# Mixing-matrix splits spread over steps 2 to 7 of cross-attention, and the residual's bias added in eight slices

## What was changed

The residual's bias is added in eight slices of one token tile, one behind each of steps 1 to 7 and one behind step 14, and its row moves to memory of its own, so that VectorE no longer waits for it in step 0. The sums of the three mixing matrices are made behind steps 1, 3 and 5, and their halves are split one a step, in steps 2 to 7, ahead of the third key's eviction on ScalarE and the fourth's on VectorE. Steps 1 to 7 are written out on GpSimd, ScalarE and VectorE, and the loop over pairs of steps begins at step 8 there; TensorE's program is unchanged. Ahead of the first token tile's statistics after the steps VectorE waits for all eight slices.

```diff
+EARLY_STEPS = 8
...
+        bias_tile = xa.take([D], F32)
...
-        bias_tile = view(sm_off + 4 * KB, [D], F32)
...
+        def mixing_of(st):
+            return divmod(st - 2, 2) if 2 <= st < 8 else None
...  GpSimd
+            def add_bias(n):
+                g.tensor_tensor(x_tok[:, n], x_tok[:, n], bias_tile, ALU.add).then_inc(s["x_biased"], 1)
+
             step(0, prev=False)
+            last_keys(0, 0)
             pool.wait_ge(s["bias_done"], 1)
             pool.wait_ge(s["ln_out"], NT)
-            g.tensor_tensor(x_tok, x_tok, bias_tile.unsqueeze(1).broadcast_to((P, NT, D)), ALU.add
-                            ).then_inc(s["x_biased"], 1)
-            last_keys(0, 0)
-            weight_sums(0)
-            step(1)
-            weight_sums(1)
-            with pool.Fori(1, STEPS // 2 - 1) as k:
+            for st in range(1, EARLY_STEPS):
+                step(st)
+                add_bias(st - 1)
+                if st % 2 and st < 6:
+                    weight_sums(st // 2)
+            with pool.Fori(EARLY_STEPS // 2, STEPS // 2 - 1) as k:
                 for par in range(2):
                     step(k * 2 + par)
             step(STEPS - 2)
-            weight_sums(2)
+            add_bias(NT - 1)
             step(STEPS - 1)
...  ScalarE, in a step
+                if mixing is not None:
+                    mixing_weights_hi(*mixing)
                 k_hi(2)
                 k_hi(3)
-                if mixing is not None:
-                    mixing_weights_hi(mixing, 0)
...
-                if mixing is not None:
-                    mixing_weights_hi(mixing, 1)
                 v_hi(1)
...  VectorE, in a step
+                if mixing is not None:
+                    mixing_weights_lo(*mixing)
                 k_lo(3)
-                if mixing is not None:
-                    mixing_weights_lo(mixing, 0)
                 if prev:
                     attention_lo(0)
                 v_lo(0)
                 if prev:
                     attention_lo(1)
-                if mixing is not None:
-                    mixing_weights_lo(mixing, 1)
                 if cur:
                     if prev:
                         dve.wait_ge(s["last_f32"], st * 2)
                     else:
-                        dve.wait_ge(s["x_biased"], 1)
                         dve.wait_ge(s["vlast_stored"], 32)
...  VectorE, and ScalarE alike
             step(0, 0, prev=False)
-            step(1, 1, mixing=0)
-            with dve.Fori(1, STEPS // 2 - 1) as k:
+            for st in range(1, EARLY_STEPS):
+                step(st, st % 2, mixing=mixing_of(st))
+            with dve.Fori(EARLY_STEPS // 2, STEPS // 2 - 1) as k:
                 step(k * 2, 0)
                 step(k * 2 + 1, 1)
-            step(STEPS - 2, 0, mixing=1)
-            step(STEPS - 1, 1, nxt=False, mixing=2)
+            step(STEPS - 2, 0)
+            step(STEPS - 1, 1, nxt=False)
             step(STEPS, 0, cur=False, nxt=False)
...
+            dve.wait_ge(s["x_biased"], NT)
             for t in range(HT):
                 last = x1(t)
```

More of the change, by code:

```diff
@@ L685, in _ @@
             step(0, 0, 16, prev=False)
-            step(1, 1, 32, mixing=0)
-            with act.Fori(1, STEPS // 2 - 1) as k:
+            for st in range(1, EARLY_STEPS):
+                step(st, st % 2, (st + 1) // 2 * 16 + 16, mixing=mixing_of(st))
+            with act.Fori(EARLY_STEPS // 2, STEPS // 2 - 1) as k:
                 step(k * 2, 0, k * 16 + 16)
                 step(k * 2 + 1, 1, k * 16 + 32)
-            step(STEPS - 2, 0, STEPS // 2 * 16, mixing=1)
-            step(STEPS - 1, 1, 0, nxt=False, mixing=2)
+            step(STEPS - 2, 0, STEPS // 2 * 16)
+            step(STEPS - 1, 1, 0, nxt=False)
             step(STEPS, 0, 0, cur=False, nxt=False)
```

## What the kernel has to compute

```python
x = x + xattn(_layernorm(x), ctx_1024, ctx_1024, mask, Wq, bq, Wk, bk, Wv, bv, Wo, bo)   # ... @ Wo.T + bo
x = x + attn(_layernorm(x), Wq, bq, Wk, bk, Wv, bv)        # s = sum(bind(k, v)); unbind(s, q)
x = x + ffn(_layernorm(x), W1, W2, Wg, bg)                 # gelu(x @ W1[e]) @ W2[e], e = argmax of the gate
```

## Baseline

| | before |
|---|---|
| median of 3 runs | 878.66 us (877.78 to 878.94) |
| the profiled execution's own time | 880.63 us |
| its span in the profile | 878.7 us |
| busy: PE, DVE, ACT, POOL | 94%, 79%, 56%, 34% |
| mean granted TensorE clock | 0.977 of full speed |

### Profiler output for the unedited kernel

One profiled execution on the slowest core, in us unless ns is written; L12 is line 12 of the kernel. 1 busy time (PEld: TensorE's weight loads), 2 busy tenths in 40 slices (PEclk: granted clock), 3 DMA queues, 4 the chain that ended last, 5 costly groups with the idle time before them and its releaser, 6 DMA issues.

```text
span 878.7 us, 18573 instructions
## 1 busy us (share of the span) xinstructions
PE 823.2 (94%) x7168; PEld 563.3 (64%) x7168; DVE 691.4 (79%) x1069; ACT 495.3 (56%) x976; POOL 298.2 (34%) x322
## 2 busy tenths in 40 slices
PE   5979999999999999999998999997699999999994
PEld 2434555555555555555554844455599999999994
DVE  6967898888888878788887767788787797778850
ACT  3525546664556665556655603434587778777850
POOL 1365454433444423344443100003131422443222
PEclk9989999999999999999999999999599999999997
DMA  9431244322444322444213241111688988889811
GB/s 344 169 105 26 74 99 100 62 62 73 98 99 98 57 67 73 98 98 98 51 48 52 54 190 48 49 48 48 219 305 309 344 303 332 323 330 326 331 32 40
DMA packets 93150, 124.98 MB, mean 142 GB/s; under 512 B 75712, under 2 KB 78336, under 8 KB 81841
## 3 DMA queue, kind: packets, MB, share of 16 engines
q1 hardware_dynamic: 90528, 117.35, 42.3%
q0 software_dynamic: 2576, 7.02, 2.2%
HBM read 100.17 MB, written 6.88 MB: 122 GB/s over the span
## 4 chain that ended last, share of the span: by engine, by line
PE 75%; DVE 10%; ACT 6%; issue 5%; DMA 3%; POOL 1%; ACTq 0%; DVEq 0%; POOLq 0%
PE bank L1281 62%; PE bank L1598 10%; ACT arena L560 4%; DVE arena L793 3%; DVE arena L942 2%; DMA arena<-arena 2%; ACT arena L753 1%; DMA arena<-l_dram,arena 1%; DVE arena L808 1%; DVE arena L920 1%; PE bank L1560 1%; DVE arena L825 1%; DVE arena L926 1%; DMA arena<-in_x_t 0%; PE bank L1570 0%
## 5 line engine op out<-in xcount | busy, mean ns | idle before, releaser
L1281 PE MATMUL bank<-arena 128*128 128x512 f16 (+7 forms) x5296 | 684.6, 291 | 19.7 <-DMA arena<-arena 6.3
L1281 PEld LDWEIGHTS bank<-arena 128*128 128x128 f16 (+1 forms) x5296 | 430.4, 100 | 271.4 <-issue 14.3
L560 ACT ACTIVATE arena<-arena 128x256 f16<-128x256 f32 (+3 forms) x293 | 252.2, 905 | 19.5 <-DVE arena L937 7.5
L793 DVE SCALAR_TENSOR_TENSOR arena<-arena 128x2048 f16<-128x2048 f32 (+2 forms) x95 | 215.7, 2285 | 29.4 <-ACT arena L560 29.2
L560 ACT ACTIVATE arena<-bank 128x512 f16<-128x512 f32 (+2 forms) x319 | 134.6, 428 | 184.7 <-PE bank L1281 123.0
L793 DVE SCALAR_TENSOR_TENSOR arena<-bank,arena 128x512 f16<-128x512 f32 (+1 forms) x286 | 141.9, 505 | 55.2 <-ACT arena L560 50.6
L1598 PE MATMUL bank<-arena 128*128 128x160 f16 x1536 | 110.0, 233 | 0.6
L1598 PEld LDWEIGHTS bank<-arena 128*128 128x128 f16 x1536 | 106.1, 98 | 2.2 <-DVE arena L1217 1.8
L637 ACT ACTIVATE arena<-arena 128x257 f32<-128x257 f32 x128 | 63.5, 498 | 71.1 <-DVE arena L928 71.1
L510 POOL DMA_INDIRECT out<-arena x16 | 45.8, 2863 | 132.7 <-DVE arena L1212 130.2
L942 DVE SCALAR_TENSOR_TENSOR arena<-arena 128x256 f16<-128x256 f32 x128 | 84.5, 720 | 0.0
(11 more groups left out here) (95 smaller groups left out, 346.2 us busy)
## 6 DMA issues: line engine op xcount, KB each, us to landing
arena<-in_w SPq DMA_DIRECT2D x64, 1024.0 KB, 5.5
arena<-in_ctx_t SPq DMA_DIRECT2D x16, 1024.0 KB, 5.1
arena<-in_awt SPq DMA_DIRECT2D x3, 1024.0 KB, 6.9
l_dram<-arena SPq DMA_DIRECT2D x4, 512.0 KB, 3.6
x_dram<-arena SPq DMA_DIRECT2D x1, 2048.0 KB, 12.9
arena<-in_x_t SPq DMA_DIRECT2D x2, 512.0 KB, 4.5
arena<-in_wq_t SPq DMA_DIRECT2D x1, 1024.0 KB, 6.8
arena<-in_x_t SPq DMA_DIRECT2D x1, 1024.0 KB, 8.9
```

The costliest lines, as they stand in the source:

```text
L560: return a.activation(dst, src, ACT.Copy, scale=scale)
L793: return v.scalar_tensor_tensor(dst, src, scale, h, ALU.mult, ALU.subtract)
L1281: last = m.matmul(out_ap, w, x, start=(n == 0), stop=(n == len(pairs) - 1))
```

## Forecast, written ahead of the run

TensorE is busy almost throughout cross-attention, so only its waits can pay: -4.7 (idle) - 2.0 (clock) + 3.3 (given back) - 2.9 (score evictions) = -6.3 us, from 878.7 to 872.4 us, range 867.5 to 877.0.

## On the chip

New time over old: 0.9979, so close to no change.

| | before | after |
|---|---|---|
| median | 878.78 us (15 runs, 877.78 to 880.77) | 877.50 us (15 runs, 875.92 to 878.92) |
| ratio | | 0.9979, 95% interval 0.9969 to 0.9988 |
| span of the profiled execution | 878.7 us | 876.3 us |
| mean granted TensorE clock there | 0.977 | 0.978 |
| busy PE, DVE, POOL (us) | 823.2, 691.4, 298.2 | 826.5, 689.4, 283.9 |

The change makes the kernel 1 to 3 us faster, about 0.2%. The profiled execution of the kernel before took 880.63 us, 1.9 us more than its median, and that of the changed kernel 878.07 us, 0.6 more; so the profiles differ by 2.4 us where the medians differ by 1.3. The forecast of 872.4 us was 5.1 us too low, and the time lies just above its range.

A forecast was written before the change was run, and what follows sets the result against it.

The forecast's parts named there:

- Step 0: Cross-attention step 0: without GpSimd's add, VectorE's low half ends near 56.8 us and TensorE's whole 4.7 us idle goes.
- Score evictions: Mixing halves ahead of the scores: one half a step removes TensorE's three waits for score evictions, 2.9 us.
- What is given back: Steps 1, 3 and 5: a 1.1 us bias slice ahead of each pair of sums gives back 3.3 us.
- The slack of 1.1 us: Per step: sums hold subtractions 3.3 us, TensorE waits up to 2.3; about 1.1 us slack should just cover a lone slice.
- The clock: After step 0's idle the clock is 0.90 for 23.26 us; undisturbed, 2.0 us more was counted as won.
- The rival named for the other side: Early steps: slices and halves overrun slack, about 1.5 us in seven steps, clock stays low: 884.9 us; chance of slower 0.07.

The follow-up runs named there:

- bias slices alone: Changed kernel with weight sums behind steps 0, 1 and 14 and both mixing halves in one step, as before the change: 874.63 us, ratio 0.9944 to the kernel before.
- mixing split alone: Changed kernel with the whole bias add, its tile and VectorE's wait in step 0 as before: 878.53 us, ratio 0.9988 to the kernel before.
- slices moved ahead, sums not: Changed kernel with only bias slices moved ahead of the same step's 257th-key operand, weight sums staying behind it: 870.84 us, ratio 0.9898 to the kernel before.
- both moved ahead: Changed kernel with bias slices and weight sums ahead of the same step's 257th-key operand: 861.49 us, ratio 0.9793 to the kernel before.

## Looking back

### Why the prediction was wrong

**Main cause of the outcome.** The change took 7.6 us of TensorE's waits away (4.71 in step 0, 2.85 for score evictions) and gave 3.7 back as longer waits for transposed probabilities, of which the three behind weight sums were now 3.30, 3.06 and 3.09 us long; and TensorE ran at its lower level behind each of these, which took back 1.7 us more in the profiled executions. With slices and sums moved to GpSimd's idle time in the same step all of these waits vanished, the clock stayed at 1.00, and the kernel took 861.5 us in place of 877.5, a ratio of 0.979 to the kernel before.

In one table, from one execution of each kernel: the stretch of TensorE from its first long run to the last short wait of cross-attention. The third row has the weight sums and both mixing halves where they were before, the fourth has the whole bias add in step 0. The last column is what the stretch takes over its waits and over the 437.2 us that the same matmuls need without any wait:

| kernel | stretch (us) | waits | the rest, over 437.2 |
|---|---|---|---|
| before | 454.9 | 13.9 | 3.9 |
| changed | 452.8 | 10.0 | 5.6 |
| bias slices alone | 448.8 | 11.1 | 0.5 |
| mixing split alone | 453.7 | 10.8 | 5.7 |
| slices moved ahead, sums not | 445.9 | 6.2 | 2.5 |
| both moved ahead | 437.2 | 0 | 0 |

**Step 0: right.** The forecast took the whole idle of 4.7 us out, because the bias add held VectorE's low half of the context. Without the add this operation took 2.28 us in place of 7.91, and the idle was gone. That the add itself and not the semaphore was the cause was shown by moving the tile and the wait and leaving the add: 879.2 us, with the same 7.91 us and the same idle. The Trainium skill says on its page "SBUF — State Buffer", section "Who interferes with whom", that a VectorE instruction with two SBUF inputs contends with a GpSimd instruction that reads SBUF, and its section "Summary: rules for kernel authors" says that the later one is blocked until the other ends. The trace agrees: the low half, begun inside the add, ended 2.2 us after it (61.74 and 59.58 us), its own length by itself; the four subtractions, both inputs in SBUF, took 5.00 us beside GpSimd's work and 1.66 without it, and the PSUM eviction between kept its 0.68 us.

**Score evictions: right.** One half a step was forecast to remove 2.9 us of waits; 2.85 went, and they went with the mixing split alone as well.

**What is given back: right in size.** A slice ahead of each of three sums was to add 3.3 us of waits; 3.7 us came. Leaving these three slices out took 1.22, 0.99 and 1.02 us off the waits, 3.2 in all. The other 0.5 came with the mixing part of the change: with the mixing split alone the three waits were 2.10, 2.09 and 2.10 us, and before 2.26, 1.77 and 1.72. The slack of 1.1 us that the forecast took for a step came from the first of these alone; behind the other two sums it was about 1.5. The slice acts by way of an operation that the forecast did not name: the subtractions took 5.00 us with it and without it, and the 128 x 4 scaling ahead of them, held until the first sum ended, took 1.77, 1.53 and 1.54 us in place of 0.56. In the steps with a slice alone TensorE did not wait, as forecast.

**The clock: wrong, and this is the step that failed.** The forecast counted 2.0 us as won, for the low clock behind the idle of step 0, and priced no clock behind the waits that it lengthened. The gain in step 0 came; the price behind the longer waits was larger. In the profiled executions the loss beside waits went from 3.9 to 5.6 us: +1.7 in place of -2.0. The two places of before (clock 0.68 from 62.44 to 70 us, 0.60 from 88 to 92 us) did go; three new ones came, one behind each wait of about 3.1 us, where the granted clock of a 20 us stretch was 0.91. An estimate from these clocks: the two places of before cost 7.56 x 0.32 + 4 x 0.40 = 4.0 us, the three new ones 3 x 20 x 0.09 = 5.4, so 1.4 more of the 1.7. Row against row, two steps behind such a wait took 55.07 us, and 53.66 behind a wait of 2.08 us where the clock stayed at 1.00: 1.4 us a dip. With the 1.7 us the sum by waits, -3.9, becomes -2.2 us, which is what the profiles show. The medians differ by 1.3 us, with an interval of 1.0 to 2.7. By them the clock took back about 2.6 us, an estimate: the profiled execution of before was one of its longer ones, at a mean clock of 0.977, and most executions of that kernel on another chip had 0.980 to 0.983, while the changed kernel had 0.977 to 0.980 in all 15.

**The rival named for the other side: did not come.** It had the single slices and halves overrun the slack in seven steps. The slices and halves by themselves did not in any. The low clock that it named did come, behind the three waits alone, and belonged into the likeliest case, since the rows of before already had a low clock behind a wait of 2.26 us.

**What stays open.** The runs don't show a length of wait at which a dip must come. In the profiled executions the clock fell behind all three waits of 3.06 to 3.30 us, behind two of five of 2.26 to 2.71 (with the bias slices alone 2.30, 2.64 and 2.71 us passed without a dip), behind four of nine of 2.07 to 2.10, and behind none of four of 1.69 to 1.77. So how much of the clock's loss a change of a wait brings is shown only for these few executions. Behind a wait without a dip two steps still took 53.66 us, where two steps without a wait follow each other after 53.0 (VectorE's maxima start at 270.54 us and, two steps later, at 323.51); where these 0.7 us lie wasn't found.

### What to carry to other kernels

Work that is to be hidden on GpSimd has to be placed by what VectorE does beside it, not by GpSimd's idle share: beside evictions from PSUM (0.68 us either way) and reductions (1.22) it was free, and beside VectorE's subtractions with two SBUF inputs and its tiny scaling on the chain to TensorE it was not. The slice of 1.28 us cost 1.0 to 1.2 us of wait there. The same 6 us of sums and slice cost 3.1 us of wait and a clock dip in one place, and nothing a few instructions earlier in the same step. And when waits are exchanged for others, price each new one with the low clock that rows show behind waits of its length: shortening three waits by 1.1 us each, with a short one of 0.5 us gone, was worth 6.7 us here, of which 3.8 were wait.

### What the runs showed of the hardware that was not expected

The same kernel runs with more or fewer dips of the clock from one execution to the next. In 16 executions of the kernel before, all on one chip, the mean granted clock was 0.977 in seven, with a median of 881.4 us, and 0.980 to 0.983 in nine, with a median of 878.6 us. This is larger than the effect of the whole change. The Trainium skill says on the page "TensorE: Matmul & The Clock Gate", in part 1, section "What's actually happening", that the clock has two levels and that its monitor runs freely, not from the kernel's start, so that the count of slow matmuls varies from run to run. The trace agrees as far as it goes: in one execution, with the slices moved ahead and the sums not, two waits of 2.07 and 2.08 us were followed by a granted clock of 1.00 and a third of 2.07 us by 0.61 for 4 us. That the monitor's phase is the reason is not shown by any run here.

A tiny operation can be held as long as a large one: VectorE's 128 x 4 scaling of the maxima, 0.17 us by itself, began inside GpSimd's 2.35 us sum, took 1.77 us and ended with it (98.85 and 98.82 us).
